# Layer 0's attention: outputs scaled and packed in the queries' layout, one product per group, and layer 1's loads issued after it

**Profile.** How to read it: one execution, slowest core, us unless ns; L and a number is a source line. 1 busy time by engine, 2 the same in 40 slices (tenths; PEclk the granted TensorE clock), 3 DMA queues, 4 the chain that set the end, 5 groups by cost and what they waited for, 6 DMA issues and landing times.

```text
span 803.7 us, 15388 instructions; the slowest of 8 cores (795.9 to 803.7 us)
## 1 busy us (share of the span) xinstructions
PE 689.7 (86%) x6186; PEld 437.6 (54%) x6186; DVE 463.4 (58%) x1006; ACT 327.9 (41%) x1004; POOL 117.3 (15%) x153
## 2 busy tenths in 40 slices
PE   5489889999999999999999999799675699756848
PEld 2146555334455565466666656498422645544636
DVE  2688635445348888756999996524453234401653
ACT  2146553213246666525676663222323232401351
POOL 1411100000022222211232231000420011100110
PEclk9779997999999999999999999799755555955888
DMA  6699215002000000000000000500500400400000
GB/s 176 162 204 268 78 52 159 1 0 88 1 1 1 1 2 2 1 1 0 1 2 1 1 1 1 210 1 1 181 0 27 121 1 1 159 4 2 1 1 4
DMA packets 27462, 38.57 MB, mean 48 GB/s; under 512 B 5632, under 2 KB 24832, under 8 KB 26496
## 3 DMA queue, kind: packets, MB, share of 16 engines
q1 hardware_dynamic: 27392, 37.60, 15.8%
HBM read 32.28 MB, written 5.31 MB: 47 GB/s over the span
## 4 chain that ended last, share of the span: by engine, by line
PE 79%; DVE 8%; issue 5%; ACT 4%; DMA 3%; SPq 0%; POOL 0%; DVEq 0%; ACTq 0%
PE ps L455 9%; PE ps L1311 8%; PE ps L476 7%; PE ps L1117 4%; PE ps L1118 4%; PE ps L1129 4%; PE ps L1286 3%; PE ps L1247 3%; PE ps L1831 3%; PE ps L770 2%; PE ps L1863 2%; PE ps L329 2%; PE ps L1500 2%; PE ps L305 2%; PE ps L1315 2%
## 5 line engine op out<-in xcount | busy, mean ns | idle before, releaser
L515 DVE TENSOR_REDUCE negmax<-ps 128x4 f32<-128x1024 f32 (+1 forms) x76 | 83.6, 1101 | 42.5 <-PE ps L1832 23.8
L559 ACT ACTIVATE prob<-ps,negmax 128x256 f32<-128x256 f32 (+1 forms) x212 | 93.3, 458 | 33.4 <-DVE negmax L515 26.8
L545 POOL TENSOR_SCALAR prob<-prob,rsum 128x256 f32<-128x256 f32 (+1 forms) x53 | 53.2, 1004 | 300.6 <-DVE rsum L519 300.6
L508 DVE COPY probT<-ps 128x512 f32<-128x512 f32 x116 | 75.1, 681 | 19.0 <-PE ps L455 18.2
L476 PE MATMUL ps<-probT,v_all 128*64 128x256 f32 x448 | 62.5, 392 | 3.9 <-issue 3.5
L525 DVE TENSOR_SCALAR prob<-prob,rsum 128x256 f32<-128x256 f32 (+1 forms) x159 | 63.4, 453 | 1.9
L455 PE MATMUL ps<-consts,prob 128*128 128x128 f32 x380 | 55.6, 289 | 0.0
L1156 DVE TENSOR_TENSOR prob<-prob,ps 128x512 f32<-128x512 f32 (+1 forms) x36 | 22.6, 628 | 55.1 <-ACT prob L1146 55.0
L455 PEld LDWEIGHTS ps<-consts,prob 128*128 128x128 f32 x380 | 42.8, 146 | 18.7 <-issue 16.1
L1146 ACT ACTIVATE prob<-ps 128x512 f32<-128x512 f32 (+1 forms) x36 | 19.8, 550 | 76.0 <-PE ps L1081 52.0
L827 DVE TENSOR_REDUCE km<-ps 128x2 f32<-128x512 f32 x64 | 41.2, 685 | 11.7 <-PE ps L730 10.3
(11 more groups left out here) (340 smaller groups left out, 1232.1 us busy)
## 6 DMA issues: line engine op xcount, KB each, us to landing
arena<-in_e SPq DMA_DIRECT2D x2, 4096.0 KB, 15.3
arena<-qkscratch SPq DMA_DIRECT2D x16, 256.0 KB, 5.3
qkscratch<-arena SPq DMA_DIRECT2D x16, 192.0 KB, 4.2
mA<-in_m SPq DMA_DIRECT2D x1, 3072.0 KB, 11.1
w<-in_w SPq DMA_DIRECT2D x1, 2240.0 KB, 18.5
w<-in_relv SPq DMA_DIRECT2D x1, 2048.0 KB, 8.9
mA<-in_m SPq DMA_DIRECT2D x1, 1920.0 KB, 11.2
qkscratch<-arena SPq DMA_DIRECT2D x8, 128.0 KB, 5.2
```

Source lines behind the costliest of these rows:

```text
L508: copy(A.probT(u, c), ps[:, 4 + c, :]).then_inc(A.moved[c].sem, 1)
L515: nc.vector.tensor_reduce(negmax[:, u % 2, :], s, X, ALU.max, negate=True).then_inc(A.maxed.sem, 1)
L545: last = nc.gpsimd.tensor_scalar(rows, rows, rsum[:, u % 4, j:j + 1], None, ALU.mult)
L559: last = nc.scalar.activation(prob3[u % 3][:, j, 0:n], s, ACT.Exp, bias=negmax[:, u % 2, j:j + 1], accum_out=sums[:, u % 4, j:j + 1])
```

**Timings so far.**

| | before |
|---|---|
| time, median of 3 runs | 806.0 us (802.63 to 816.91) |
| profiled execution, time | 805.51 us |
| profiled execution, span of the slowest core | 803.7 us |
| TensorE busy over the span | 689.7 us (86%) |
| VectorE busy over the span | 463.4 us (58%) |

**Task.**

```python
x = x + tanh(g_xattn[0]) * L0_xattn(layernorm(x), ctx, ctx, ...)   # this one
x = x + tanh(g_ffn[0])   * L0_ffn(layernorm(x), ...)
...
def L0_xattn(query, key, value, ...):
    q, k, v = rope(query @ Wq + bq), rope(key @ Wk + bk), value @ Wv + bv   # 16 heads of 8
    attn = softmax(q k^T / sqrt(8))         # per head, 256 x 256
    out = (attn @ v).transpose(0, 2, 1, 3).reshape(B, S, 128)
    return out @ Wo + bo
```

**Modification.** After the copy to SBUF a group is transposed as before; VectorE now inverts the 16 sums and multiplies the transposed outputs by them there, reading PSUM and writing a packed tile of 128 queries by 16 x 8 columns. One transpose takes it back, VectorE copies it from PSUM, and one product with a packed output weight projects it. GpSimd's spreading and the second set of four transposes are gone. The packed weight `wo0` is a new load: 16 DMAs of 8 rows of 128 floats (4 KB each), issued behind `part_sp`; the first group's product waits for it. The loads `w1` and `w2` of later layers, which stood behind `m0`, now wait for the attention's end. Scores run 5 pairs ahead and no longer 6. The two copies of turned maxima become one.

```diff
+        wo0_rows = a["w0"].rearrange("(j r) i n -> i j r n", r=32)
+        wo0 = q_st[:, :, :].rearrange("p c s -> p (c s)")[:, 9 * P:10 * P]
         loads = {
+            "wo0": [(wo0[32 * i + HD * j:32 * i + HD * j + HD, :], wo0_rows[5 + i, j, 0:HD, :]) for i in range(4) for j in range(4)],
...
-        AHEAD = 6
+        AHEAD = 5
...
-        inverse_wide = q_st[:, :, :].rearrange("p c s -> p (c s)")[:, 12 * P:16 * P]
+        out_by_query, out_by_value = (q_st[:, :, :].rearrange("p c s -> p (c s)")[:, i * P:i * P + P] for i in (10, 11))
...
-        def a0_turn_sums(pe, G):
+        def a0_by_query(pe, G):
             pe.wait_ge(a0["gathered"], G + 1)
-            for m in range(4):
-                mm = nc.tensor.transpose(ps[:, 6 + G % 2, tile(m)], onorm[:, tile(m)], ident[:, :])
-            mm.then_inc(a0["summed"], 1)
-
-        def a0_widen(pe, G):
-            pe.wait_ge(a0["spread"], G + 1)
-            for m in range(4):
-                mm = nc.tensor.transpose(ps[:, 6 + G % 2, tile(m)], inverse_wide[:, tile(m)], ident[:, :])
-            mm.then_inc(a0["widened"], 1)
+            for i in range(4):
+                mm = nc.tensor.transpose(ps[:, 6 + G % 2, tile(i)], onorm[:, tile(i)], ident[:, :])
+            mm.then_inc(a0["by_query"], 1)
+
+        def a0_by_value(pe, G):
+            pe.wait_ge(a0["inverted"], G + 1)
+            nc.tensor.transpose(ps[:, 6 + G % 2, 0:P], out_by_query, ident[:, :]).then_inc(a0["by_value"], 1)
 
         def a0_project(pe, G):
+            if G == 0:
+                pe.wait_ge(ld["wo0"], 16 * len(loads["wo0"]))
             pe.wait_ge(a0["normed"], G + 1)
-            for m in range(4):
-                mm = nc.tensor.matmul(ps[:, 6 + G % 2, 0:P], w0[:, 5 + m, :], onorm[:, tile(m)], start=(m == 0), stop=(m == 3))
-            mm.then_inc(a0["outed"], 1)
+            nc.tensor.matmul(ps[:, 6 + G % 2, P:2 * P], wo0, out_by_value, start=True, stop=True).then_inc(a0["outed"], 1)
...
-                    for g in range(2):
-                        ins = nc.vector.tensor_copy(max_rows[rows_of(g, 24), G % 2, :], ps[rows_of(g, 24), 3, 0:P])
-                    ins.then_inc(a0["copied"], 1)
+                    rows = slice(0, 64 + 24)
+                    nc.vector.tensor_copy(max_rows[rows, G % 2, :], ps[rows, 3, 0:P]).then_inc(a0["copied"], 1)
                 if n >= 6 and n % 4 == 2:
                     G = (n - 6) // 4
-                    v.wait_ge(a0["summed"], G + 1)
-                    nc.vector.reciprocal(inverse0.rearrange("p (m j) -> p m j", m=4),
-                                         ps[:, 6 + G % 2, HD:HALF:32].rearrange("p (m j) -> p m j", m=4)).then_inc(a0["inverted"], 1)
+                    v.wait_ge(a0["by_query"], G + 1)
+                    quads = ps[:, 6 + G % 2, :].rearrange("p (h r) -> p h r", r=32)
+                    link(v, nc.vector.reciprocal(inverse0, quads[:, :, HD]))
+                    nc.vector.tensor_tensor(out_by_query.rearrange("p (h d) -> p h d", h=H), quads[:, :, 0:HD],
+                                            inverse0.unsqueeze(2).broadcast_to([P, H, HD]), ALU.mult).then_inc(a0["inverted"], 1)
                 if n >= 7 and n % 4 == 3:
                     G = (n - 7) // 4
-                    v.wait_ge(a0["widened"], G + 1)
-                    nc.vector.tensor_tensor(onorm[:, :], onorm[:, :], ps[:, 6 + G % 2, :], ALU.mult).then_inc(a0["normed"], 1)
+                    v.wait_ge(a0["by_value"], G + 1)
+                    nc.vector.tensor_copy(out_by_value, ps[:, 6 + G % 2, 0:P]).then_inc(a0["normed"], 1)
...
-            def spread(G):
-                pool.wait_ge(a0["inverted"], G + 1)
-                if G:
-                    pool.wait_ge(a0["widened"], G)
-                nc.gpsimd.tensor_copy(inverse_wide.rearrange("p (j r) -> p j r", r=32),
-                                      inverse0.unsqueeze(2).broadcast_to([P, 16, 32])).then_inc(a0["spread"], 1)
...
             load("x", "c", "ctx", "w0", "c2", "t")
             part_sp(sp)
-            load("m0", "w1", "w2")
+            load("wo0", "m0")
             sp.wait_ge(x_done, x_before(1))
-            load("e1a")
+            load("w1", "w2", "e1a")
```

More of the change, by code:

```diff
@@ L219, in build @@
         d_sb = probT[:, 1, :, :]
-        ld = {k: sem("ld_" + k) for k in ("x", "c", "ctx", "w0", "c2", "t", "m0", "w1", "e1", "w2", "f2", "w3", "m3", "r3", "out")}
+        ld = {k: sem("ld_" + k) for k in ("x", "c", "ctx", "w0", "c2", "t", "m0", "wo0", "w1", "e1", "w2", "f2", "w3", "m3", "r3", "out")}
         ld["e1a"] = ld["e1b"] = ld["e1"]
@@ L417, in build @@
         attn_totals.update({x: 2 * B for x in ("gathered", "inverted", "normed", "outed", "stored", "pool_normed", "turned0", "moved0",
-                                               "projected", "moved1", "staged")})
+                                               "projected", "moved1")})
         def attention(width, causal, units):
@@ L691, in build @@
         a0.update({"parted": attn_sems["pool_normed"], "turned": attn_sems["turned0"], "copied": attn_sems["moved0"],
-                   "less_max": attn_sems["turned1"], "summed": attn_sems["projected"], "widened": attn_sems["moved1"],
-                   "spread": attn_sems["staged"]})
+                   "less_max": attn_sems["turned1"], "by_query": attn_sems["projected"], "by_value": attn_sems["moved1"]})
         GROUPS, PAIRS = 2 * B, 8 * B
-        AHEAD = 6
+        AHEAD = 5
         flat_km = km[:, :, :].rearrange("p j s -> p (j s)")
@@ L813, in a0_pe @@
                 if n >= 6 and n % 4 == 2:
-                    a0_turn_sums(pe, (n - 6) // 4)
+                    a0_by_query(pe, (n - 6) // 4)
                 if n >= 7 and n % 4 == 3:
-                    a0_widen(pe, (n - 7) // 4)
+                    a0_by_value(pe, (n - 7) // 4)
                 if n >= 8 and n % 4 == 0:
@@ L867, in a0_act @@
                     act.wait_ge(a0["outed"], G + 1)
-                    nc.scalar.activation(att[:, tile(G)], ps[:, 6 + G % 2, 0:P], ACT.Identity, bias=col(C_BO0)).then_inc(a0["stored"], 1)
+                    nc.scalar.activation(att[:, tile(G)], ps[:, 6 + G % 2, P:2 * P], ACT.Identity, bias=col(C_BO0)).then_inc(a0["stored"], 1)
         def a0_pool(pool):
-            def spread(G):
-                pool.wait_ge(a0["inverted"], G + 1)
-                if G:
-                    pool.wait_ge(a0["widened"], G)
-                nc.gpsimd.tensor_copy(inverse_wide.rearrange("p (j r) -> p j r", r=32),
-                                      inverse0.unsqueeze(2).broadcast_to([P, 16, 32])).then_inc(a0["spread"], 1)
             for G in range(GROUPS):
@@ L887, in a0_pool @@
                 pool.wait_ge(a0["parted"], G + 1)
[L888 to L891, removed]
         l0_projected, l0_turned, l0_summed = ([sem(f"L0_{x}_{what}") for x in "qk"] for what in ("projected", "turned", "summed"))
```

**Effect.** Change in run time: +0.68%.

| | before | after |
|---|---|---|
| median | 806.75 us (6 runs, 802.63 to 877.09) | 811.5 us (6 runs, 809.06 to 822.54) |
| ratio, with its 95% interval | | 1.0068 (1.0035 to 1.01) |
| profiled execution, time | 805.51 us | 812.12 us |
| profiled execution, span of the slowest core | 803.7 us | 810.3 us |
| profiled execution, mean span of the eight cores | 799.9 us | 802.9 us |

The kernel is slower by 0.68%, which is 5.5 us on 806.75; the interval reaches from 2.8 to 8.1 us. TensorE does 4.7 us less work in the traces, so time was lost elsewhere. The chain of work that ended last (part 4 of the page of the kernel after) says where.

A forecast was written before the change was run, and what follows sets the result against it. It took TensorE's wait for the new weight to outweigh the faster attention, with VectorE then limiting steady groups: +12.5 + 1.5 - 8.5 = +5.5 us on some 804 to 806, so 810 us, range 799 to 817.

The forecast's parts named there:

- first projection later: Layer 0's attention: sixteen weight loads land near 74 us, so TensorE stands still before the first projection, +12.5 us.
- pause leaves a low clock: After TensorE's wait for the weight: some microseconds at 1.2 GHz, as when the stage starts, +1.5 us.
- new order of work: Layer 0's attention: steady groups about 4 us, drain about 2.5, last group's end about 2; gain 8.5 us.
- later loads moved: Loads for later layers: first needed at 231.6 us, over 100 us later, so no cost or gain was counted.
- The gain in steady work: Steady groups of layer 0's attention: 0.9 us less per group over 4.5 groups, about 4 us.
- VectorE becomes the limit: Steady groups: VectorE loses only about 0.6 us, gains a chained pair reading PSUM, and limits near 6.7 to 6.9 us.
- Drain and end: End of layer 0's attention: about 2.5 us gained while the pipeline drains, about 2 us at the last group's end.
- one pair less of lead for the scores: Scores in layer 0's attention: running five pairs ahead leaves the maxima just in time; no cost was counted.

The follow-up runs named there:

- the scores 6 ahead: Kernel after with the packed weight's loads issued before the trip, scores 6 pairs ahead, not 5: mean span 790.5 ± 0.8 us against 789.2 ± 0.8.
- the loads early: Kernel after with the packed weight loaded before the trip, w1 and w2 put back behind m0: mean span 791.0 ± 0.6 us against 788.7 ± 0.7.

**Why the prediction was right, and where it was not.**

**The main cause.** The kernel is 0.68% slower because TensorE stands still in front of the first projection until a newly added weight has landed, and that costs more than the new order of work gains. The sixteen small loads of this weight are issued behind the queries' and keys' trip through device memory; in the slowest core the pause is 16.66 us, over all cores 12.8 us in the mean. With these loads issued before the trip instead, and nothing else of the kernel after changed (called "the weight first" below), the cores spanned 7.7 us and, on a second chip, 9.4 us less than in the kernel before, in the mean of those with a granted clock above 0.85. With the loads and the wait added to the kernel before, and its old products kept, they spanned 10.7 us more. For the slowest core, the metric, that gain is not shown in full: the only execution of the weight first with all cores above 0.85 took 802.45 us, and the kernel before took 802.63 us at its best, on another chip; two close variants, with the scores 6 ahead and with the loads early, took 799.40 and 798.66.

The prediction said 810 us against a measured 811.5, and its main step, this wait, was right. The sum, term by term, for the end of the attention in the mean of the eight cores ("start" is the first projection, "end" the first load that waits for the attention; the traces come from three chips):

| term | forecast | measured | from |
|---|---|---|---|
| first projection later | +12.5 | +10.7 | start 60.7 to 71.4 us in the two traces |
| pause leaves a low clock | +1.5 | +0.9 to +1.8 | 47.3 us from start to end with the wait, 46.4 and 45.5 in the two traces of the weight first |
| new order of work | -8.5 | -7.4 to -8.3 | 53.8 us with only the later layers' loads moved, 46.4 and 45.5 with the weight first |
| later loads moved | 0 | -1.9 | 55.7 us before, 53.8 with only the loads moved |
| sum | +5.5 | +2.3 | end 116.4 to 118.7 us in the two traces |

Where two traces give two values, the sum is the same with either.

- **The wait.** The forecast took TensorE to the first projection at 61.14 us and the landing "near 74 us", a pause of 12.5 us. The pause was 12.8 us in the mean, but TensorE reached it about 2 us earlier (58.6 us against a start of 60.7 in the kernel before), so the start moved by 10.7. In the cores the landing was between 67 and 77 us, since the trip ends at another time in each and sixteen issues take 5.6 to 7.6 us. The mean came out 1.8 us better, the slowest core worse (76.8 us).
- **The low clock.** It came as forecast, and the size is near. The granted clock was 0.53 for 6.3 us after the pause, and the first group took 9.48 us and not 6.88. No run separates the clock from the other engines' filling up again, and with the wait added to the kernel before the time from start to end was 56.0 us against 55.7, so the 1.5 us is not shown as a fixed price.
- **The gain in steady work.** Right in size: 7.68 to 6.88 us a group, 0.8 and not 0.9. The reason given, that VectorE becomes the limit, is not borne out: VectorE is busy 6.02 of 7.00 us and TensorE still has work in flight for 6.89. Between 90 and 97 us VectorE waits 0.61 us for a score and TensorE's weight load 0.39 us for VectorE's copy, so each waits for the other; no run isolates which of them sets the pace. The new projection takes 0.49 us, where a quarter of 1.16 was forecast.
- **Drain and end.** In one core each of the kernel with only the later loads moved and of the one with the weight first, the last two periods between projections shrank from 12.15 to 9.12 us, 3.0 against a forecast of 2.5, and from the last projection to the stage's end it was 3.3 and became 2.0 us. The copy-to-store time of the last group shrank by 1.7 us where 2 were forecast.
- **The step that failed: the later loads have over 100 us of slack, so moving them changes nothing.** They were looked at only for when their data are needed. Their traffic, while they run, holds up TensorE: with only them moved the attention shortened by 1.9 us in the traces (the span by 0.7 ± 0.9 us, not clear of noise), and with them put back into the kernel with the weight first it grew by 1.8 us and the span by 2.3 ± 0.9 us. The kernel before has pauses of 1.0 to 2.8 us in seven cores, each ending soon after a late block of instructions had landed; the kernel after has none.
- **The slowest core.** The forecast read one core and took it for all. The metric is the slowest, and the gap between it and the mean of the cores is 3.8 us in the profiled execution before and 7.4 after. Of the 6.6 us between the two spans, 3.0 is the mean and 3.6 this gap. The kernel now waits for the trip's end, which differs from core to core by 8 us, where before it did not. That this dependence widens the gap fits the per-core starts of this execution, but other executions speak against it: in four more of the kernel after the gap was 4.3 to 5.9 us, in two more of the kernel before 3.4 and 4.9, and with the weight first, which does not wait for the trip's end at the projection, it was 10.2 us in one. So the cause of the gap is open.

So the forecast of 5.5 us agrees with the measured 5.5 us (2.8 to 8.1) partly by luck: a gain of 1.9 us from the moved loads and a shorter mean delay of the start were missed, and so was the slowest core's extra delay. For one pair less of lead for the scores no effect clear of noise was found: with the lead put back to 6 in the kernel with the weight first, the span was 790.5 ± 0.8 us against 789.2 ± 0.8.

**What to carry to other kernels.**

Before a new operand is added, find the place in the queue's program order at which its load will be issued, and compare that with the first use; here SP stood idle ahead of the trip, from 6.5 to 20.7 us in the kernel before, and with the sixteen issues put there 8.5 us of it were still left. An engine that works in order turns one late operand into a pause of the whole pipeline; in the profiled execution the core with the latest load was also the slowest. A load that is far ahead of its use is not free for that: look at what else runs while it moves.

**What the runs showed of the hardware.**

- **Traffic holds up TensorE's instructions.** Beside bulk loads (DMA share 0.78 to 1.00, 283 to 319 GB/s) TensorE pauses for 1 to 2.8 us, nearly always between instructions that wait for nothing the profile shows, in most cores at the same line of the program. With the loads of layers 1 and 2 moved away the pauses become rarer and shorter, and with them put back they return. They do not go altogether: with those loads late and a 1.9 MB load left behind the trip, three cores still have one of 0.7 to 0.9 us, and with the weight first five have one of 0.8 to 1.9 us in one trace and one has one of 0.7 us in another. Under the same traffic TensorE otherwise works without a gap (7.70 of 7.70 us at 324 GB/s). What is late is the instructions: the page of the profile lists a queue of them, 49 packets with 0.80 MB, about 16 KB each, and TensorE's 12,372 counted instructions make some 250 to a packet. All 34 pauses of 0.7 us or more at 60 to 90 us in the eight traces end 1.1 to 1.7 us after such a packet has landed. The Trainium skill, "Runtime: NRT & Kernel Launch", section "Instruction fetch mechanics", says that engines refill their instruction memory by DMA in blocks of 16 KiB and that crossing a block is "mostly hidden". The packet size agrees; the crossing was hidden in the stretches without traffic, where no such pause reaches 0.7 us, and not always beside these loads.
- **Small DMAs have a price on the issuing engine.** Sixteen loads of 4 KB took 5.6 to 7.6 us of SP's time to issue behind the trip, 0.35 to 0.47 us each, for 64 KB in all; ahead of it, right behind the first inputs, they took 6.1 to 10.4 us.
- **The clock after a pause.** After TensorE's 16.66 us pause the granted clock was 0.53 over 6.3 us, that is mostly 1.2 GHz, and then 1.00. A short pause can be enough: with the weight first, after one of 1.9 us, the granted clock was 0.50 for 2 us, while in the kernel before it stayed at 1.00 after one of 2.8 us in another core.
